# Sixteen casting copies of weights issued one per three matrix products, and a few scalar operations moved to the start of VectorE's program

### Which function is being tuned?

```python
xn = layernorm(x)
# attention over the last 250 positions
qkv = xn @ in_proj_w.T                      # q and k get rotary embedding
s = softmax(mask(q @ k.T * 64 ** -0.5)) @ v
s = s @ out_proj_w.T
# feed-forward with weights of +1 and -1
h = concatenate([xn, -xn])
h = relu(s0 * (h @ (k0 ? 1 : -1))) * 2
h = relu(s1 * (h @ (k1 ? 1 : -1))) * 2
f = s2 * (h @ (k2 ? 1 : -1))
out = x + s * silu(f)
```

### Which lines change?

When the copies are issued, and where the scalars are computed.

GpSimd issued the sixteen copies one after the other once the first product of block 0's second layer was done (`p_w1` counts products). Now copy `i` waits for product `3 * i + 1`, so that the last one is issued after product 46 of 56. On VectorE the seven small operations that compute the signs and scales (`sg`, `sab`, `fin`) stood behind the four layer-norm tiles and the first two weight conversions; now they stand behind the statistics of the first tile, ahead of the rest.

```diff
--- before.py
+++ after.py
@@ -448,8 +448,8 @@
                 if b == 0 and kind in ("qk", "v"):
                     load_cast(n)
 
-            e.wait_ge(p_w1, 1)
             for i in range(16):
+                e.wait_ge(p_w1, 3 * i + 1)
                 e.dma_start(dwps.ap()[i], dwp.ap()[i]).then_inc(s_wps, 16)
             for b in range(NB):
                 for half in range(2):
@@ -1028,13 +1028,7 @@
                 e.tensor_add(dst[:, g * 512:(g + 1) * 512], tr[:], sw[:]).then_inc(v_rope, 1)
                 return own + 3
 
-            for t in range(4):
-                own = ln_stat(t, xb0[t], s_x[t], 16)
-                if t:
-                    ln_norm(t - 1, xb0[t - 1])
-            ln_norm(3, xb0[3])
-            conv0(0)
-            conv0(1)
+            own = ln_stat(0, xb0[0], s_x[0], 16)
             e.wait_ge(s_const, 48)
             e.tensor_scalar(sg[:], sc[:], 0.0, 2.0, op0=ALU.is_ge, op1=ALU.mult).then_inc(v_own, 1)
             own += 1
@@ -1053,6 +1047,12 @@
             e.wait_ge(v_own, own)
             e.tensor_scalar_mul(sg[:, 0:1], sg[:, 0:1], 0.5).then_inc(v_scal, 1)
             e.tensor_scalar_mul(sg[:, 1:2], sg[:, 1:2], H2_SCALE).then_inc(v_scal, 1)
+            for t in range(1, 4):
+                own = ln_stat(t, xb0[t], s_x[t], 16)
+                ln_norm(t - 1, xb0[t - 1])
+            ln_norm(3, xb0[3])
+            conv0(0)
+            conv0(1)
             for b in range(NB):
                 e.wait_ge(s_tab, 32 * (b + 1))
                 if b == 1:
```

### Where does the old version spend its time?

The page is one execution under the profiler, slowest core; times in us unless marked ns, Lnnn a source line. Parts: engine busy times, 40 slices in busy tenths (PEclk is TensorE's granted clock), DMA queues, the critical chain, the costliest instruction groups (busy, mean ns, idle before and its releaser), DMA issues.

```text
span 1710.5 us, 33302 instructions; the slowest of 8 cores (1704.5 to 1710.5 us)
## 1 busy us (share of the span) xinstructions
PE 1603.2 (94%) x12160; PEld 1076.5 (63%) x12160; DVE 702.6 (41%) x1663; ACT 645.6 (38%) x1232; POOL 35.4 (2%) x68
## 2 busy tenths in 40 slices
PE   3999049999999999999999999999999999999998
PEld 1447037888544478888644468888844448888853
DVE  3777026665125543333215553333413553333312
ACT  2226026676112244554302235454411234444411
POOL 0001000000000000000000000000000000000000
PEclk9999569999999999999999999999999999999999
DMA  8778975666453344434443344344444334343342
GB/s 216 170 190 164 132 191 189 220 205 214 116 171 108 110 148 137 137 130 143 136 148 127 108 136 139 131 140 136 134 135 151 114 113 132 125 132 129 125 131 78
DMA packets 69469, 247.75 MB, mean 145 GB/s; under 512 B 8512, under 2 KB 8640, under 8 KB 69056
## 3 DMA queue, kind: packets, MB, share of 16 engines
q1 hardware_dynamic: 63936, 220.46, 38.8%
q0 software_dynamic: 5376, 25.17, 9.3%
HBM read 220.43 MB, written 50.33 MB: 158 GB/s over the span
## 4 chain that ended last, share of the span: by engine, by line
PE 90%; DMA 6%; another core or an unknown queue 1%; issue 1%; DVE 1%; SPq 0%; ACT 0%; DVEq 0%; ACTq 0%
PE ps L665 45%; PE ps L689 13%; PE ps L565 13%; PE ps L592 6%; PE ps L578 3%; PE ps L542 3%; DMA ring<-k 2%; PE ps L510 2%; DMA w1s<-ring 2%; PE ps L525 2%; PE ps L494 2%; DMA k0b<-k0b 2%; PE ps L479 0%; ACT wS L777 0%
## 5 line engine op out<-in xcount | busy, mean ns | idle before, releaser
L665 PE MATMUL ps<-h,ring 128*128 128x256 f16 x6400 | 766.5, 274 | 2.5 <-DVE ring L910 2.5
L665 PEld LDWEIGHTS ps<-h,ring 128*128 128x128 fp8e4 x6400 | 617.9, 98 | 101.0 <-issue 21.4
L760 ACT ACTIVATE P<-T,mng 128x384 f16<-128x384 f32 (+2 forms) x256 | 149.9, 586 | 278.9 <-DVE mng L1086 278.9
L1086 DVE CUSTOM_DVE_ANT_0 T<-ps,mask 128x384 f32<-128x384 f32 (+2 forms) x256 | 126.4, 530 | 309.8 <-PE ps L494 309.5
L565 PE MATMUL ps<-xn,ring 128*128 128x512 f16 x1024 | 232.0, 381 | 8.2 <-ACT h L814 8.2
L689 PE MATMUL ps<-ring,h 128*128 128x512 fp8e4 x1024 | 224.4, 379 | 0.0
L565 PEld LDWEIGHTS ps<-xn,ring 128*128 128x128 fp8e4 x1024 | 100.4, 98 | 130.2 <-issue 10.3
L814 ACT ACTIVATE h<-ps,sg 128x512 f16<-128x512 f32 x128 | 87.8, 687 | 250.5 <-PE ps L565 229.4
L689 PEld LDWEIGHTS ps<-ring,h 128*128 128x128 f16 x1024 | 99.5, 98 | 118.8
L769 ACT ACTIVATE P<-P,rec 128x384 f16<-128x384 f16 (+2 forms) x128 | 76.3, 596 | 134.8 <-DVE rec L1108 134.8
L592 PE MATMUL ps<-xn,ring 128*128 128x512 f16 x512 | 122.4, 385 | 4.2 <-DMA ring<-wp 4.2
(11 more groups left out here) (71 smaller groups left out, 1096.9 us busy)
## 6 DMA issues: line engine op xcount, KB each, us to landing
ring<-w1s SPq DMA_DIRECT2D x168, 512.0 KB, 3.5
ring<-k SPq DMA_DIRECT2D x64, 512.0 KB, 4.1
ring<-wps SPq DMA_DIRECT2D x48, 512.0 KB, 3.3
w1s<-ring SPq DMA_DIRECT2D x32, 512.0 KB, 7.7
w1s<-wS SPq DMA_DIRECT2D x24, 512.0 KB, 7.9
ring<-w0s SPq DMA_DIRECT2D x24, 512.0 KB, 4.2
xb<-x SPq DMA_DIRECT2D x16, 512.0 KB, 5.9
ring<-wp POOLq DMA_DIRECT2D x16, 512.0 KB, 8.4
```

The costliest lines, as they stand in the source:

```text
L665: ins = e.matmul(ps[bk][:, ab * 256:ab * 256 + 256], w[:, (ab * 16 + kc) * 128:(ab * 16 + kc) * 128 + 128], h1[:, form * HF + kc * 256:for ...
L760: e.activation(Pb[n % 2][:, cs], Tb[n % 2][:, cs], AF.Exp, bias=mng[:, col:col + 1], scale=-1.0, accum_out=sums[:, col:col + 1]).then_inc( ...
L1086: e.tensor_tensor_reduce(Tb[n % 2][:, hh * 384 + f:hh * 384 + 384], ps[4 + hh][:, f:384], mask[:, f:384], scale=-0.125, scalar=3.0e38, op0 ...
```

### How fast was the old version?

| what | before |
|---|---|
| median of 3 runs (lowest to highest) | 1724.67 us (1710.87 to 1726.11) |
| the profiled execution: own time / span of its slowest core | 1712.13 us / 1710.5 us |
| TensorE busy (share of the span) | 1603.2 us (94%) |
| VectorE busy | 702.6 us (41%) |
| ScalarE busy | 645.6 us (38%) |
| DMA queue of the sync engine: MB, share of 16 engines | 220.46, 38.8% |
| DMA queue of GpSimd: MB, share of 16 engines | 25.17, 9.3% |

### What did the forecast say?

TensorE was taken to bound the kernel except where data are late. 4 + 69 - 10 gave 63 us less: 1649 us from the profiled 1712, 1662 from the median 1725; it took 1655 us, range 1633 to 1684.

### What happened to the run time?

Faster: a run takes 3.0% less time than it did.

The changed kernel is faster. Its median is 1671.61 us (4 runs, 1661.69 to 1731.81) beside 1717.77 us before (4 runs); the ratio is 0.9704 with a 95% interval of 0.9619 to 0.9788. Timed a second time, beside other runs of the kernel before, the ratio was 0.9742 (0.9722 to 0.9761), a narrower interval inside the first one. The ratios and intervals leave out executions in which half the chip ran at a lower clock, such as the one of 1731.81 us; the medians count them.

The account below looks back on a forecast made before the run.

Parts of the forecast that it names:

- the late load and the wait behind it: Block 0's second layer: copies fill the DMA engines, a weight load is late, VectorE waits 68.3 us, TensorE loses 66.4 us.
- The stall: Block 0's second layer: with the copies spread, TensorE's 66.4 us wait and 2.5 us of low clock disappear, about 69 us.
- What comes back: Block 0's second layer: spread copies bring 1 to 2 us of new stall in each of seven sub-stages, 10 us.
- The mechanism of what comes back: Block 0's second layer: engines come near full, loads land some us later, and VectorE, already waiting up to 3.8 us, stalls.
- The early scalars: Start: scalars computed ahead, while VectorE waits for x, save 4 us of TensorE's 8.2 us wait for ScalarE's eviction.
- The first part: Start: next q and k products move up by roughly 1.9 us of scalar work, rotary steps staying behind the second conversion.
- The way in which the time would have stayed: Block 0's second layer: every copy delays VectorE's load, 10 us stalls per sub-stage, about 1730 us; chance of within 1%, 0.04.

### Why was the prediction right, and which of its terms were mis-sized?

**The main cause.** The kernel became 2.6% to 3.0% faster because sixteen casting copies from DRAM to DRAM no longer stand in the DMA engines together. Before, they were all issued in 8.4 us at the start of block 0's second layer. The engines then moved one packet of the copies for each packet of the other queue (256 and 256 in 40 us), and the copies' packets took 2.4 us each beside 0.15 us. A weight store took 57.0 us to land and the load that needed its buffer another 34.8 us, VectorE waited 68.3 us for the load with the attention steps behind it, and TensorE stood still for 66.4 us. The prediction had the late load and the wait behind it; the late store, which is the longer of the two delays, it did not name. With the spreading of the copies alone the kernel took 0.9755 (0.973 to 0.978) of its time before; with the early scalars alone, 0.9991 (0.9976 to 1.0006); with both, 0.9742 (0.9722 to 0.9761).

**The stall, predicted as 69 us to be removed: right.** The sum was 66.4 us of waiting and 2.5 us of slow matmuls behind it. With the copies left out altogether the layer took 199.1 us (mean of the cores), and with them together 268.5 us, so they cost 69.4 us.

**What comes back, predicted as 10 us: too small by half.** The prediction compared what sixteen copies need of the engines with what was free, found them nearly equal, and allowed 1 to 2 us of stall in each of seven sub-stages. Its 4.1 us of all engines for a copy took everything that moved from 170 to 210 us for copies; the copies alone moved 4.19 MB there, eight of them, which is 4.9 us each. The spread copies cost 19.1 us in one profile (218.2 us with them, 199.1 us without) and 24.0 us in another. Two things were left out or mis-sized. TensorE's waits were 14.5 us in the first of the two, 13.3 us more than without the copies. And most stalls were followed by slow matmuls: on the slowest core, behind four stalls of 2.05 to 4.58 us (behind a fifth of 1.49 us not), four groups of 54 took 8.40, 7.54, 7.14 and 7.67 us instead of 6.00, together 6.8 us. The prediction had counted such slow matmuls in the one large stall and not in the small ones that replace it. The granted clock of two such sub-stages was 0.90 and 0.95, where undisturbed ones had 1.00; the page TensorE: Matmul & The Clock Gate of the Trainium skill ("Part 1: The HAM clock gate") has two levels, 1.2 and 2.4 GHz, and the trace agrees, with 0.50 granted in the long stall of before (from 200 to 238 us) and 1.00 in full work.

**The mechanism of what comes back: right, and sharper than predicted.** The prediction named full engines and late loads, and left open whether the amount alone counts or also how the copies are laid out in time. The layout counts: the same sixteen copies in four groups of four took 1691.9 us (41.5 us of waits), one every three products 1670.4 us (14.5 to 19.1 us), and two per sub-stage, after its first and third product, 1651.7 us (7.5 us). Without any copy it was 1640.8 us (1.2 us). Shown is that copies queued together cost more. That the last step is worth 19 us on the medians and 15 us on the ratios (0.9742 to 0.9652) because no copy stands near the sixth product, which releases the load that VectorE needs next, is likely but not separated from the smaller number of copies in some sub-stages. The traces of the kernels with one copy per three products speak for it in part: on the chains of waits of their 24 cores the 43 loads that went out within 0.3 us of a copy took 10.3 us on average and the 71 others 9.0 us, where without copies it was 7.1 us; but the slowest load of all, 14.6 us, was one whose last copy had been issued 8.1 us before it and the next 3.4 us after it.

**The early scalars, predicted as 4 us: about 1 us.** The 4 us were 1.9 us of scalar work that VectorE no longer does behind the second weight conversion, and 2 us of a feature tile that TensorE gets done while it waits. The first part is the step that failed. VectorE did start its rotary steps 1.9 us sooner (2.8 us instead of 4.7 us after that conversion began), but TensorE did not wait for them before: it went on when the scalars and an eviction were done, 5.64 us after the conversion began (slowest core). Now it waits for the first rotary step, which takes 2.7 us, and goes on at 5.69 us. So only the tile was gained: the next feature tile begins 11.4 us after the conversion's start with early scalars (mean of 48 cores) and 12.9 us with late ones (16 cores), 1.5 us sooner. The first store of the second layer came at 144.2 us on average in the six profiles with early scalars and at 145.1 and 145.7 us in the two without: some 1.2 us, less than the 2 to 5.5 us by which the end of the load in front of the conversion differs between cores of one execution. Whether moving the rotary steps ahead of that conversion would gain the rest wasn't tried.

**The sum.** Predicted were 4 + 69 - 10 = 63 us less; the mean span of the cores fell by 51.9 us (1706.9 to 1655.0), which is 1.6 us at the start and 50.3 us in the layer. In the second timing it was 44 us (1712.4 to 1668.1, the means behind the ratio). The range of 1633 to 1684 us holds the measured 1671.6 us, but nearer to its upper end than to the predicted 1655 us. Of the 63 us, 11 to 19 us did not come: 9 to 14 us by which what comes back was mis-sized, and 3 us from the scalars. The way in which the time would have stayed (stalls of 10 us a sub-stage) did not come for copies one by one; four at a time made four stalls of 11 to 13 us.

### What carries over to other kernels?

Background transfers that nobody needs soon should be issued against the program's progress, a few at a time, and not where the first of them becomes possible: queued together they delayed a load on another queue by nearly 80 us here, more by way of the store that had to free its buffer (57.0 us instead of 7.4) than directly (34.8 us instead of 5.9). Compare the packets too: here both queues moved 256 in 40 us, and the one whose packets held 3.6 KB got 23 GB/s beside one whose packets held 16.4 KB. When a large transfer has to share the engines, find the load with the least slack between its release and its use, and try to issue the transfer away from its release; here two copies per sub-stage away from it were worth another 15 us (ratio 0.9742 to 0.9652) for the same bytes. A short stall can cost more than its own length: behind four of five, TensorE ran at the lower clock for a while, at 1.1 to 2.4 us each.

### What did the runs show that had not been expected?

- The price of a copy depends on its company. In the stretch from 142 to 340 us, these lines of GpSimd's queue (packets, MB, share of 16 engines) of before and of after give 0.385 x 198 / 16 = 4.8 us of all engines' time for a copy when sixteen are queued together, and 0.218 x 198 / 15 = 2.9 us when they are spread:

```profile
q0 software_dynamic: 512, 8.39, 38.5%
```

```profile
q0 software_dynamic: 480, 7.87, 21.8%
```

- The harm of a group of four copies hardly depended on its place in the sub-stage (stalls of 10.8, 11.9, 12.8 and 11.5 us): the first acted through a late store, the others through the load itself, the last of them on a load that went out 16 us after the group's first copy.
- Spread copies make the cores differ: in one execution with one copy per three products the layer took 213.2 us on one core and 233.6 us on another, without copies 197.5 to 201.3 us. The slowest core sets the time, and no run here shows why one core meets the copies worse than another.
